# The opening of a gated cross-attention kernel: nine warm-up products, one high half on VectorE, a split load

**Trace summary.** The page is one execution under the profiler, slowest core; times in us unless marked ns, Lnnn a source line. Parts: engine busy times, 40 slices in busy tenths (PEclk is TensorE's granted clock), DMA queues, the critical chain, the costliest instruction groups (busy, mean ns, idle before and its releaser), DMA issues.

```text
span 296.5 us, 4924 instructions
## 1 busy us (share of the span) xinstructions
PE 288.2 (97%) x1638; PEld 252.7 (85%) x1638; DVE 190.5 (64%) x327; ACT 172.3 (58%) x364; POOL 161.3 (54%) x132
## 2 busy tenths in 40 slices
PE   6999999999999999999999999999999999999992
PEld 3989988888899988888899988888889998888881
DVE  3787647887574357787675237778667335777755
ACT  4686765656646555757735555667644656555442
POOL 0000774958936544866953645585981953555302
PEclk9999999999999999999999999999999999999997
DMA  7997286637461732647573451756744332543101
GB/s 274 420 333 174 105 284 206 205 133 234 147 214 63 259 130 58 229 158 264 178 211 106 126 187 72 264 176 197 241 145 150 121 116 105 169 150 108 36 37 71
DMA packets 15426, 50.83 MB, mean 171 GB/s; under 512 B 1712, under 2 KB 1968, under 8 KB 15152
## 3 DMA queue, kind: packets, MB, share of 16 engines
q1 hardware_dynamic: 15408, 50.60, 51.2%
HBM read 43.25 MB, written 7.34 MB: 171 GB/s over the span
## 4 chain that ended last, share of the span: by engine, by line
PE 96%; DMA 1%; ACT 1%; issue 0%; DVEq 0%; POOL 0%; POOLq 0%; DVE 0%
PE gate_ps L279 14%; PE gate_ps L281 13%; PE gate_ps L286 13%; PE ctx_ps L286 5%; PE ctx_ps L279 5%; PE ctx_ps L281 5%; PE q_ps L286 4%; PE q_ps L279 4%; PE q_ps L281 4%; PE am_bank L286 4%; PE am_bank L281 4%; PE am_bank L279 4%; PE score_ps L279 4%; PE score_ps L281 4%; PE score_ps L286 4%; PE pT_ps L331 3%
## 5 line engine op out<-in xcount | busy, mean ns | idle before, releaser
L849 POOL TENSOR_TENSOR memT_lo<-mems_raw,memT_hi 128x752 fp32r<-128x752 f32 x30 | 56.0, 1866 | 77.8 <-ACT memT_hi L509 77.8
L849 POOL TENSOR_TENSOR mem_lo<-mems_raw,mem_hi 128x768 fp32r<-128x768 f32 x30 | 56.2, 1874 | 3.5 <-ACT mem_hi L509 3.5
L712 DVE SCALAR_TENSOR_TENSOR work<-work,x_rows 128x512 f32<-128x512 f32 (+1 forms) x29 | 40.8, 1408 | 0.6
L634 ACT ACTIVATE am<-am_bank,share 112x256 f32<-112x256 f32 x32 | 15.2, 476 | 44.2 <-PE am_bank L286 44.2
L666 DVE TENSOR_TENSOR pT_lo<-pT_ps,pT_hi 128x336 fp32r<-128x336 f32 x32 | 16.2, 508 | 35.8 <-ACT pT_hi L509 35.7
L720 DVE SCALAR_TENSOR_TENSOR work<-work,rstd,norm_w 128x512 f32<-128x512 f32 (+1 forms) x29 | 35.3, 1220 | 1.0 <-POOL rstd L910 1.0
L279 PE MATMUL gate_ps<-wgx_hi,xT_hi 128*128 128x512 f32 x112 | 32.4, 398 | 0.0
L281 PE MATMUL gate_ps<-wgx_lo,xT_hi 128*128 128x512 f32 x112 | 31.8, 392 | 0.0
L286 PE MATMUL gate_ps<-wgx_hi,xT_lo 128*128 128x512 f32 x112 | 31.6, 391 | 0.0
L534 ACT ACTIVATE probs<-score_ps,shift 112x375 f32<-112x375 f32 x32 | 18.4, 574 | 22.4 <-DVE shift L680 22.4
L541 ACT ACTIVATE work<-work 128x512 f32<-128x512 f32 (+1 forms) x29 | 17.8, 614 | 21.4 <-DVE work L712 21.4
(11 more groups left out here) (123 smaller groups left out, 656.5 us busy)
## 6 DMA issues: line engine op xcount, KB each, us to landing
mems_raw<-in_mems SPq DMA_DIRECT2D x32, 760.0 KB, 4.5
x_rows<-in_x SPq DMA_DIRECT2D x28, 256.0 KB, 4.9
out<-work SPq DMA_DIRECT2D x27, 256.0 KB, 5.1
xT_raw<-in_xT SPq DMA_DIRECT2D x8, 640.0 KB, 5.8
xT_raw<-in_xT SPq DMA_DIRECT2D x3, 512.0 KB, 5.1
work<-in_wgT SPq DMA_DIRECT2D x1, 1024.0 KB, 7.7
x_rows<-in_wgT SPq DMA_DIRECT2D x1, 1024.0 KB, 11.0
first_raw<-in_first SPq DMA_DIRECT2D x1, 512.0 KB, 3.9
```

The lines of the kernel that those rows point to most:

```text
L712: dve.scalar_tensor_tensor(out=h[:, t % 2, cols], in0=u[:, cols], scalar=0.5, in1=x_rows[:, t % X_SLOTS, cols], op0=ALU.mult, op1=ALU.add) ...
L849: return pool.tensor_tensor(out, in_, high.bitcast(F32), ALU.subtract)
```

**Old kernel.**

| | before |
|---|---|
| time, median of 3 (lowest to highest) | 297.26 us (296.61 to 298.44) |
| the profiled execution's own time, and its span | 298.28 us, 296.5 us |
| TensorE (PE) busy | 288.2 us, 97% of the span |
| VectorE (DVE) busy | 190.5 us, 64% |
| ScalarE (ACT) busy | 172.3 us, 58% |
| GpSimd (POOL) busy | 161.3 us, 54% |
| the chain that ended last, TensorE's part | 96% |
| granted TensorE clock, mean of the span | 0.995 |
| the transfers to the core's memory from 8.0 to 12.0 us | 417 to 439 GB/s |

**Task.**

```python
memory_proj = einsum('bme,de->bmd', memory, W_mem)
scores = einsum('bnd,bmd->bnm', x, memory_proj) / sqrt(512)
memory_context = einsum('bnm,bmd->bnd', softmax(scores), memory_proj)
gate = sigmoid(concat([x, memory_context]) @ W_gate.T + b_gate)
fused = x + gate * memory_context
out = fused * rsqrt(mean(fused ** 2) + 1e-6) * norm_w
```

**Change tried.** The warm-up has nine products where it had eight. VectorE makes the high half of the first part of x's first piece, by a copy, as soon as the first transfer has landed; ScalarE made it behind the high half of the first part of W_mem. The second piece of x is loaded as two transfers with a semaphore each, and ScalarE's high half of its first part waits for the first of them alone.

```diff
--- before.py
+++ after.py
@@ -43,7 +43,7 @@
 MEMT, MEM = EC * KEVEN, KC * E
 UNITS = [(0, 256), (256, 320), (576, 320)]
 PIECES = len(UNITS) * EC
-WARM_UP = 8
+WARM_UP = 9
 SPLIT_AT = (4, 6, 7)
 ALL = slice(0, D)
 HALVES = [slice(0, D // 2), slice(D // 2, D)]
@@ -157,6 +157,7 @@
 
         wmT_loaded, vectors_loaded = sem("wmT_loaded"), sem("vectors_loaded")
         first_loaded, wgx_loaded, wgc_loaded = sem("first_loaded"), sem("wgx_loaded"), sem("wgc_loaded")
+        x1_loaded = sem("x1_loaded")
         x0_hi_ready, x0_lo_ready = sem("x0_hi_ready"), sem("x0_lo_ready")
         x1_hi_ready, x1_lo_ready = sem("x1_hi_ready"), sem("x1_lo_ready")
         wgc_hi_ready, wgc_lo_ready = sem("wgc_hi_ready"), sem("wgc_lo_ready")
@@ -210,7 +211,10 @@
 
             sp.dma_start(firsts[0], first_d[:, 0]).then_inc(first_loaded, 16)
             sp.dma_start(firsts[1], first_d[:, 1]).then_inc(xT_loaded[0], 16)
-            load_xT(0, 1)
+            c, n = UNITS[1]
+            middle = DC * c + DC // 2 * n
+            sp.dma_start(xT_raw[:, DC * c:middle], xT_d[0, :, DC * c:middle]).then_inc(x1_loaded, 16)
+            sp.dma_start(xT_raw[:, middle:DC * (c + n)], xT_d[0, :, middle:DC * (c + n)]).then_inc(xT_loaded[1], 16)
             sp.dma_start(wgc_raw, wgT_d[:, DC:2 * DC]).then_inc(wgc_loaded, 16)
             load_memory(0, 0)
             sp.dma_start(wgx_raw[:], wgT_d[:, 0:DC]).then_inc(wgx_loaded, 16)
@@ -549,7 +553,6 @@
             c, n = UNITS[0]
             act.wait_ge(first_loaded, 16)
             high(wm_hi[:, 0:half], wm_halves[0]).then_inc(wm_hi_ready, 1)
-            high(xT_hi[:, 0:half, c:c + n], x0_halves[0]).then_inc(x0_hi_ready, 1)
             act.wait_ge(xT_loaded[0], 16)
             high(wm_hi[:, half:DC], wm_halves[1]).then_inc(wm_hi_ready, 1)
             high(xT_hi[:, half:DC, c:c + n], x0_halves[1]).then_inc(xT_hi_ready, 1)
@@ -571,8 +574,9 @@
                 high(wmT_hi[:, c], wmT_raw[:, c]).then_inc(wmT_hi_ready, 1)
 
             c, n = UNITS[1]
+            act.wait_ge(x1_loaded, 16)
+            high(xT_hi[:, 0:half, c:c + n], raw_of(1, 0, half)).then_inc(x1_hi_ready, 1)
             act.wait_ge(xT_loaded[1], 16)
-            high(xT_hi[:, 0:half, c:c + n], raw_of(1, 0, half)).then_inc(x1_hi_ready, 1)
             high(xT_hi[:, half:DC, c:c + n], raw_of(1, half, DC)).then_inc(xT_hi_ready, 1)
             q_high(0, 0, 0, first_ps)
             q_high(0, 0, 1, first_ps)
@@ -726,6 +730,8 @@
             dve.memset(eps[:], EPS).then_inc(constants_ready, 1)
             half = DC // 2
             c, n = UNITS[0]
+            dve.wait_ge(first_loaded, 16)
+            dve.tensor_copy(xT_hi[:, 0:half, c:c + n], x0_halves[0]).then_inc(x0_hi_ready, 1)
             dve.wait_ge(wm_hi_ready, 1)
             low(wm_lo[:, 0:half], wm_halves[0], wm_hi[:, 0:half]).then_inc(wm_lo_ready, 1)
             dve.wait_ge(x0_hi_ready, 1)
```

**Outcome.** Change in run time: -0.28%.

| | before | after |
|---|---|---|
| time, median of 22 | 297.38 us | 296.50 us |
| lowest to highest | 296.55 to 299.10 us | 296.31 to 297.52 us |
| executions above 298 us | 8 of 22 | 0 of 22 |
| the profiled execution: time, span | 298.28, 296.5 us | 296.31, 294.5 us |

The ratio is 0.9972, with a 95% interval from 0.9958 to 0.9985. The lowest time moved by 0.24 us and the highest by 1.58: the change mostly took a tail away. The two profiled executions stand 1.97 us apart, more than twice the distance of the medians; the one of the changed kernel, 296.31, is the fastest of its 22.

A forecast was written before the change was run, and what follows sets the result against it. TensorE, busy 97% of the span, was taken as the bound. An opening some 2.2 us shorter, including the 0.55 us earlier start, less a little lost to later transfers, gave 2.0 us: 295.3 us, 8 in 10 between 294.2 and 297.0.

The forecast's parts named there:

- The step that failed: After the idle gap behind the warm-up, TensorE restarts at its lower level, 0.63 us a pair, rising near 9.9 us.
- The earlier start: At TensorE's first real products: VectorE's copy beside ScalarE's has both high halves ready at about 5.3 us, starting about 0.55 us earlier.
- The split: At the second x piece, on ScalarE from 7.46 us before: loaded in two, it begins earlier and keeps up; no size given.
- The gap as what sets the level: Behind the warm-up: nearly closing the 1.14 us gap could bring TensorE's rise from near 9.9 to near 6 to 7 us.
- The bound by operands: In the 24 opening products: x's last low half, at 7.85 us, makes them end at about 8.4, not 10.64, some 2.2 us.
- The other side: In the opening: remaining gap keeps the level low, VectorE's low halves slip up to 0.69 us; about 297.5 us, no chance given.

**Why the prediction missed: a step that holds in some executions was taken to hold in all.**

- **The main cause of the outcome.** The kernel before has two kinds of opening, told apart by which of TensorE's two clock levels (1.2 and 2.4 GHz) its first real products run at. In the execution first profiled (298.28 us) TensorE came out of the idle gap of 1.14 us behind its warm-up products at the lower level, 0.63 us for a pair of products with 256 columns, and rose near 9.9 us; in a second profile of the same kernel (297.02 us) it came out of a gap of 1.08 us at the upper one, 0.40 us a pair. In its profile the changed kernel has no gap, and it had no execution above 297.52 in 22, where before had 8 above 298. With the gap filled by three more warm-up products and nothing else changed, none of 12 executions was above 298 us, where 19 of 35 of before were, and the median went from 298.02 to 297.10. Over all eight profiles of this case, the three with the late rise took 297.89 to 298.28 us and the five others 296.31 to 297.31. The other part of the gain lies in the executions of before outside the tail: the 14 at or under 298 us have a median of 296.92, 0.42 above the 296.50 of the changed kernel. There the load of the second piece of x in one transfer binds: in four profiles of kernels with it that do not rise late, the weight products behind the opening start 4.91 us after ScalarE begins on that piece, whenever the first products started (5.18 to 5.93). In the profile of the changed kernel, with the split, this bound is gone: the first weight product starts at 12.07 us, where the four have 12.62 to 13.01.
- **The step that failed.** The prediction said that the engine starts again at the lower level after the gap, as if in every execution, and took 2.0 us from the median of 297.26. But the profile it read was an execution of 298.28, a full microsecond above that median, and the table beside it said so. Between the profiles the 2.0 us came as forecast: the span went from 296.5 to 294.5. Between the medians it was 0.88 us (297.38 to 296.50), since many executions of before had no lower level to lose: 14 of 22 were at or under 298 us.
- **The predicted time.** 295.3 us was forecast; the median was 296.50, inside the range from 294.2 to 297.0, and the move was within 1%, as held most likely. A saving of 2.0 us taken from the 298.28 of the profiled execution gives 296.3, which is what the changed kernel's own profiled execution took (296.31). There is some luck in that: it was the fastest of 22, and its first transfer landed 0.10 us earlier than in the profile of before. From 298.28 to the median of 296.50 it is 1.78 us.
- **The earlier start, 0.55 us forecast.** It was 0.72 us between the profiles (5.93 to 5.21), 0.62 of it by the change and 0.10 by the earlier landing. The forecast let VectorE's copy, at up to the 0.69 us of its subtraction, set the start; it took 0.43, and ScalarE's half of W_mem (0.63 us) sets it now. By itself it was worth nothing in the profile that shows it: with the copy alone, in an execution at the upper level, the products started at 5.18, waited 0.33 and 0.27 us for the second piece of x, and the time was 297.22, no better than the 297.02 of the kernel before at that level, where that piece came 0.34 us earlier. The median of twelve was 297.15, with four of them near 296.5.
- **The split, said to "keep up".** Right in the changed kernel, and more than a detail. With the load in one transfer ScalarE began on the second piece at 7.46 to 8.10 us, as the five profiles of kernels with it show; with two it began at 6.78 without a wait in the changed kernel, where TensorE then waited for no part of this piece, at 6.93 with eight warm-up products and, after a wait, at 7.40 with four. With eight warm-up products, copy and split ten of twelve executions took 296.18 to 296.91 us; with eight and the copy without the split seven of twelve took 297.14 to 297.34. These two were measured on different chips, and no run has the split alone.
- **The gap as what sets the level.** Right in direction. With the gap filled by eleven products and nothing else changed the median was 297.10 against 298.02 and no execution went above 297.5; with the change made but only four products, and so a gap of 2.20 us behind the same early start, the median was 297.76 and none was under 297.38. Too strict was that the level always falls behind 1.1 us.
- **The bound by operands.** The 24 products of the first piece were forecast to end 2.2 us earlier, at about 8.4 instead of 10.64, held at the end by the last low half of that piece, with four products behind it. Their last pair ended at 8.71 (8.31 and 0.40) instead of 10.88 (10.48 and 0.40): 2.17 us between the two profiles, with both ends set 0.2 to 0.3 us early. But that low half was not what held them: it was there at 7.69 (7.00 and 0.69), and TensorE, whose pairs then started 0.24 us apart without a wait, came to its four products at 8.07. The size is right, the reason is not.
- **The other side.** The remaining gap was to keep the level low and the copy to delay the low halves, for 297.5 us. In the profile of the changed kernel there is no gap left, and no delay: VectorE's first low half started 0.66 us after the landing, as before (5.19 and 4.53, 5.29 and 4.63). The first half of it does occur with one warm-up product less: an execution with a gap of 0.56 us ran at the lower level until 9.8 and took 297.89.

The Trainium skill, in "TensorE: Matmul & The Clock Gate", section "What's actually happening", says that the point of the rise differs from run to run, with where the first product falls in a window that runs freely, and gives half a microsecond either way. These traces agree that it differs, and by more: with the first product at 1.20 us in every one of them, the rise came inside the warm-up (its eight products in 3.19 us), in the gap behind it, at about 6.9, or at 9.8 to 9.9 us, this last only where a gap of 0.56 us or more lay in between.

What stays open: executions without a trace cannot be put to either level one by one, so the share of the tail, and with it how the 0.88 us divides between tail and earlier start, is told by times alone. Nor is the length of the gap separated from the length of the warm-up: eleven, nine or four products change both. With the warm-up of eight products kept and the gap shortened by the copy, 2 of 24 executions stand apart at the slow end (297.89 and 298.59), which speaks for the gap, but there the real products also start earlier. Some executions of before took 296.4 to 296.6 us, under the 297.02 of its profile at the upper level; none of these was traced, nor the four such with the copy alone. An earlier landing of the second piece might do it: by the four profiles, whose times are 289.2 to 289.4 us above ScalarE's start on that piece, 296.5 us would need a start near 7.2 (an estimate), and the earliest seen with one transfer is 7.46. And whether the ninth product is still needed once copy and split are there is not settled: without it two of twelve were at 297.89 and 298.59, with it none of 22 above 297.52, while the medians are 296.45 and 296.50.

**What to carry to other kernels.**

Before a saving is subtracted from a median, compare the profiled execution's own time with that median; where it lies a microsecond off, profile the unchanged kernel again and see which part of the opening differs. Warm-up products should reach to the first real product, since here a gap of 1.1 us was followed by the upper level in one profiled execution (297.02 us) and by the lower one in another (298.28 us). An earlier start is kept only as far as the next operand comes in time (here it was lost where the second piece of x came at 8.05 us), so follow each operand of the first ten microseconds to its transfer before counting it.

**What the hardware showed that was not expected.**

- The level behind an idle gap is not fixed by the length of the gap: 1.14 us led to the lower one and 1.08 us to the upper one in two executions of the same kernel, and 0.56 us to the lower one in a third (the change with eight warm-up products). With the operands no earlier than before and the gap at 0.71 us (nine products) or none (eleven), one of 24 executions was above 298 us; of the kernel before 33 of 74 were.
- The printed granted clock does not show this: 1.00 in the stretch from 5.90 to 9.90 us both with 18 and with 31 products, and a mean of the span of 0.995 and 0.994.
- A copy of 128x512 from float32 to fp32r took 0.43 us on VectorE and 0.63 on ScalarE, a subtraction of the shape 0.69 on VectorE. The Trainium skill, in "VectorE: DVE Perf Modes", section "Mode 2×_2P — use both read ports for one tensor", says that a copy with one source can use both read ports and a tensor_tensor cannot; these rows agree in direction, with 0.43 against 0.69 us, and do not show the ports.
- The second piece of x, 640 KB in one transfer with the same two transfers ahead of it, let ScalarE begin between 7.46 and 8.10 us in five profiles, a scatter of 0.64 us.
